# Down and output weights of a gated delta-rule and expert layer: a few large transfers in the opening instead of two pieces per head

## What was changed

The 30 `late` steps leave SyncE's list with their waits. In their place come nine transfers in the opening, behind the beta broadcasts of heads 0 and 1 and ahead of the weights of head 2: five for the down weights (four, four, four and one tiles, and the short 14th tile, 96 rows, on its own) and four for the output weights (four heads, 512 KB, each). The counts that the readers wait for change with them. No other engine's list changes.

```diff
--- before.py
+++ after.py
@@ -38,9 +38,8 @@
 REST = FALL - (FM - 1) * P
 TURN = 3
 TURNS_LEFT = 3
-EXPERT_LOADS = 4 * HK + FM
-HEAD_LOADS = 2
-WO_LOADS = H
+EXPERT_LOADS = 4 * HK + -(-(FM - 1) // 4) + 1
+WO_LOADS = 4
 PARTS = 1
 BETA_PARTS = 1
 EARLY_CHUNKS = TURN * TURNS_LEFT
@@ -168,11 +167,11 @@
 POOL_ENDING = """
     f_sum:11 tree:11 f_sum:12 tree:12 f_sum:13 tree:13 f_sum:14 tree:14 f_sum:15 tree:15"""
 SP_OPENING = """
-    load:2 beta.0:2 spread_u:0 load:3 beta.0:3 spread_q:0 late.0:0 spread_u:1 late.1:0 load:4"""
+    load:2 beta.0:2 spread_u:0 load:3 beta.0:3 spread_q:0 spread_u:1 load:4"""
 SP_ORDER = """
-    beta.0@3 spread_q@0 late.0@0 spread_u@1 late.1@0 load@4"""
+    beta.0@3 spread_q@0 spread_u@1 load@4"""
 SP_ENDING = """
-    beta.0:15 spread_q:12 late.0:12 spread_u:13 late.1:12 spread_q:13 late.0:13 spread_u:14 late.1:13 spread_q:14 sel:0 late.0:14 spread_u:15 late.1:14 spread_q:15"""
+    beta.0:15 spread_q:12 spread_u:13 spread_q:13 spread_u:14 spread_q:14 sel:0 spread_u:15 spread_q:15"""
 
 
 def run(order, slots, steps):
@@ -489,15 +488,13 @@
                     load_beta(n, i)
             wo_by_head = wo.rearrange("(h p) n -> p h n", p=P)
 
-            def load_late(n, i):
-
-                at = HEAD_LOADS * n + i
-                sp.wait_ge(s.err_filled, NT * n + 2 * (i + 1))
-                if at < FM:
-                    sp.dma_start(k.down_w[0:min(P, FALL - at * P), at, :], down_t[at * P:min((at + 1) * P, FALL), :]
-                                 ).then_inc(k.weights_loaded, 16)
-                else:
-                    sp.dma_start(k.wo_s[:, at - FM, :], wo_by_head[:, at - FM, :]).then_inc(k.wo_loaded, 16)
+            whole = down_t[0:(FM - 1) * P, :].rearrange("(m p) n -> p m n", p=P)
+            for m in range(0, FM - 1, 4):
+                sp.dma_start(k.down_w[:, m:min(m + 4, FM - 1), :], whole[:, m:min(m + 4, FM - 1), :]
+                             ).then_inc(k.weights_loaded, 16)
+            sp.dma_start(k.down_w[0:REST, FM - 1, :], down_t[(FM - 1) * P:FALL, :]).then_inc(k.weights_loaded, 16)
+            for h in range(0, H, H // WO_LOADS):
+                sp.dma_start(k.wo_s[:, h:h + H // WO_LOADS, :], wo_by_head[:, h:h + H // WO_LOADS, :]).then_inc(k.wo_loaded, 16)
 
             def spread_queries(n):
 
@@ -527,7 +524,7 @@
                 sp.wait_ge(s.f_proj, H)
                 sp.dma_start(sel[:, 0:FROUT * P], expert_sel_d).then_inc(s.sel_loaded, 16)
 
-            steps = dict(load=load_weights, sel=load_sel, beta=load_beta, late=load_late, spread_q=spread_queries, spread_u=spread_inverse)
+            steps = dict(load=load_weights, sel=load_sel, beta=load_beta, spread_q=spread_queries, spread_u=spread_inverse)
             walk(SP_OPENING, steps)
             run(SP_ORDER, SLOTS, steps)
             walk(SP_ENDING, steps)
```

## The program it belongs to

```python
xn = _layernorm(x, axis=-1)
# attention, per head: q, k, v = xn @ Wq, Wk, Wv, normed, convolved over 4 tokens, silu
def step(Sst, inp):
    qt, kt, vt, gt, bt = inp
    Sst = Sst * jnp.exp(gt)[..., :, None]
    err = vt - jnp.einsum('bhk,bhkv->bhv', kt, Sst)
    Sst = Sst + bt[..., None, None] * kt[..., :, None] * err[..., None, :]
    ot = jnp.einsum('bhk,bhkv->bhv', qt, Sst)
    return (Sst, ot)
...
out = (normed * jax.nn.sigmoid(gate)).reshape(b, s, -1)
s = jnp.einsum('bse,ed->bsd', out, Wo)
# experts: g = silu(xn @ Wg), u = xn @ Wu, out_e = (g * u) @ Wd, weighted and summed, plus the shared one
g = _silu(_L0_ffn_ref(xn, ...))
x = x + s * g
```

## Where the time went without the edit

| | |
|---|---|
| Time, median of 3 runs | 498.98 us (496.33 to 503.12) |
| Profiled execution, its own time | 494.53 us |
| Its span (slowest core, core 3) | 492.6 us; all cores 484.5 to 492.6 us |
| Busy: TensorE matmul / VectorE / ScalarE / GpSimd | 448.3 / 353.8 / 342.2 / 74.3 us (91 / 72 / 69 / 15%) |
| DMA traffic | 24.34 MB, 49 GB/s on average |

### One profiled run, no edit

The page is one execution under the profiler, slowest core; times in us unless marked ns, Lnnn a source line. Parts: engine busy times, 40 slices in busy tenths (PEclk is TensorE's granted clock), DMA queues, the critical chain, the costliest instruction groups (busy, mean ns, idle before and its releaser), DMA issues. The chain is left out here.

```text
span 492.6 us, 22904 instructions; the slowest of 8 cores (484.5 to 492.6 us)
## 1 busy us (share of the span) xinstructions
PE 448.3 (91%) x9388; PEld 310.8 (63%) x9388; DVE 353.8 (72%) x995; ACT 342.2 (69%) x834; POOL 74.3 (15%) x138
## 2 busy tenths in 40 slices
PE   1847999999999999999999999999889989899997
PEld 1424666766666666666666666676666667666886
DVE  2486779797988889897979797979687865343100
ACT  2556688878797979797989888887759651564100
POOL 2030303031212213030303030302030210000000
PEclk9979699999999999999999999999889977998999
DMA  5842021221202020302030303022101010000000
GB/s 124 218 170 69 11 75 29 69 63 35 75 23 83 15 83 15 83 16 89 6 94 4 94 9 89 19 80 57 39 3 30 3 34 4 17 2 25 1 11 12
DMA packets 26042, 24.34 MB, mean 49 GB/s; under 512 B 15315, under 2 KB 20787, under 8 KB 25939
## 3 DMA queue, kind: packets, MB, share of 16 engines
q1 hardware_dynamic: 25939, 22.87, 16.7%
HBM read 21.49 MB, written 0.29 MB: 44 GB/s over the span
## 5 line engine op out<-in xcount | busy, mean ns | idle before, releaser
L1305 DVE TENSOR_TENSOR KB<-KB,tree 128x256 f32<-128x256 f32 (+1 forms) x112 | 46.5, 415 | 24.6 <-PE pair_p L703 15.8
L550 POOL TENSOR_TENSOR f_fix<-f_series,f_pos 128x512 f32<-128x512 f32 x16 | 20.4, 1274 | 269.7 <-DVE f_series L1243 269.7
L560 POOL TENSOR_TENSOR tree<-tree 128x384 f32<-128x384 f32 (+2 forms) x96 | 47.9, 499 | 44.3 <-ACT tree L994 38.0
L1316 DVE TENSOR_TENSOR KQ<-KQ,tree 128x384 f32<-128x384 f32 x96 | 52.5, 547 | 0.0
L756 PEld LDWEIGHTS solve_p<-T,pairT 32*32 32x32 f32 x2048 | 23.3, 110 | 30.8 <-issue 18.8
L639 PE MATMUL proj<-xnT,weights 128*128 128x512 f32 x64 | 37.2, 664 | 5.4 <-DVE acc_k L1229 5.4
L1075 ACT ACTIVATE X<-solve_p 128x64 f32<-128x64 f32 (+1 forms) x96 | 25.1, 261 | 23.7 <-PE solve_p L756 16.6
L654 PE MATMUL fv_p<-xnT,weights 128*128 128x512 f32 x64 | 37.9, 682 | 1.0 <-DVE f_series L1243 1.0
L1229 DVE SCALAR_TENSOR_TENSOR acc_v<-fv_p,par,acc_v 128x511 f32<-128x511 f32 (+2 forms) x48 | 35.7, 745 | 1.0
L1229 DVE SCALAR_TENSOR_TENSOR acc_k<-proj,par,acc_k 128x511 f32<-128x511 f32 (+2 forms) x48 | 35.5, 740 | 0.2
L703 PEld LDWEIGHTS pair_p<-KQ,KB 128*32 128x32 f32 x2048 | 23.5, 114 | 17.2 <-issue 11.5
(11 more groups left out here) (199 smaller groups left out, 1105.0 us busy)
## 6 DMA issues: line engine op xcount, KB each, us to landing
weights<-in_wh SPq DMA_DIRECT2D x16, 512.0 KB, 4.0
betaT<-beta_scratch SPq DMA_DIRECT2D x16, 256.0 KB, 3.6
wo_s<-in_wo SPq DMA_DIRECT2D x16, 128.0 KB, 2.4
gate_w<-in_gate_t SPq DMA_DIRECT2D x4, 440.0 KB, 9.7
up_w<-in_up_t SPq DMA_DIRECT2D x4, 440.0 KB, 10.6
down_w<-in_down_t SPq DMA_DIRECT2D x13, 128.0 KB, 2.8
AqT<-Aq_blocks SPq DMA_DIRECT2D x64, 8.0 KB, 2.3
V_tok<-in_x SPq DMA_DIRECT2D x1, 512.0 KB, 5.1
```

The source lines that it names most:

```text
L560: pool.tensor_tensor(decays(n, l + 1).unsqueeze(2), of[:, :, 0:1], of[:, :, 1:2], ALU.mult).then_inc(s.tree_step, 1)
L1305: dve.tensor_tensor(early, early, of[:, 0:last // (2 * L), 1:2].broadcast_to([P, last // (2 * L), L]), ALU.mult).then_inc(s.decay_step, 1)
L1316: dve.tensor_tensor(late, late, of[:, :, 0:1].broadcast_to([P, (KQT * P - first) // (2 * L), L]), ALU.mult).then_inc(s.decay_step, 1)
```

## On the chip

Slower: a run takes 1.4% more time than it did.

The kernel takes 505.49 us (median of 20 runs) against 498.11 us before (20 runs): ratio 1.0136, 95% interval 1.0099 to 1.0173, so about 6.8 us slower. That is outside the forecast range, whose top was 503.0 us, though still within the 2% that had the chance of 0.92.

A forecast was written before the change was run, and what follows sets the result against it. The prediction took TensorE, busy for 91% of the span, to bound the kernel. With 0 us lost and 0 to 1 us gained, it held no change likeliest: 498.5 us, between 494.5 and 503.0 us.

The forecast's parts named there:

- Removed waits are worth nothing: SyncE's queue: 28.7 us in 8 waits for output-weight pieces, time before the next inverse spread anyway, counted 0 us on TensorE's path.
- The burst takes 16.5 us and head 2's weights land in time: Opening: 3.9 MB at 237 GB/s, over at 48 us; head 2's weights land at 52 us, 9 us before first use.
- The strongest rival named: Opening: bulk at 103 GB/s takes 38 us, TensorE stands still 12 us, time 511 us; slower by over 2%: chance 0.05.
- the list of ways: SyncE's queue: the change can act only by freeing that queue or holding up something behind the new bulk.
- Sum: 0 us lost: Whole kernel: 0 us lost, 0 to 1 us gained from fewer transfers beside the heads.

## Looking back

### Why the prediction was wrong

It forecast no change (498.5 us, between 494.5 and 503.0 us); measured were 505.49 us against 498.11 us, ratio 1.0136.

**The main cause.** The nine transfers put 3.9 MB on the DMA engines at once. TensorE's own code comes through the DMA engines too, 16 KB at a time, and two of these code transfers fall due while the burst runs and begin late. At two places, 126 pairs of weight load and matmul apart, TensorE stands still 4.6 us in sum on the mean of the cores instead of 1.1 us, and after that it runs with 25.7 us of low clock in the stretch of 25 to 85 us instead of 12.7 us. Together this makes 7.2 us at the second inverse spread (the copy that spreads head 1's inverse, at 88.0 us instead of 80.8 us), and 7.1 us of it are still there at the tenth. Without the transfers, with the last matmuls reading other tiles in their place and all else as in the changed kernel, it took 498.4 us, ratio 1.0024 (0.9981 to 1.0067). With 48 instructions added ahead in TensorE's program, both stops moved by exactly 24 pairs of weight load and matmul: they belong to the code. With the same burst moved to head 6 the same happened there, 3.9 us of stops, 6.8 us of low clock where the kernel before has none, and 6.7 us of time.

**The split between stop and clock** is read from means of traces of one execution each: 3.5 us of the 7.2 us are the longer stops, 3.7 us the rest. The same bytes in thirty small transfers at the place of the burst bear it out: there the stops were 2.3 us instead of 4.6 us with nearly the same low clock (24.8 us), and the second inverse spread came 4.9 us late, again 3.7 us more than the longer stops make. The kernel before has low stretches too, on single cores up to 17 us in the opening, so the clock's part is a mean over cores, and no run isolates it from the stops.

**Removed waits are worth nothing: right.** The prediction put 0 us on the waits that leave SyncE's list (28.7 us in eight waits for the output weights alone). Without any of the 30 pieces and without the burst the ratio was 1.0024 (0.9981 to 1.0067): no gain that shows.

**The burst takes 16.5 us and head 2's weights land in time: right in what it decides, off in the details.** The forecast had the burst over at 48 us, by the rate of the gate weights, 237 GB/s, and head 2's weights landed at 52 us. On core 5 the last of the burst landed at 52.4 us, 20.6 us after the first issue (189 GB/s), and head 2's weights at 55.2 us: issuing the nine transfers held SyncE for 10.7 us, and then 12.5 us passed to the landing. They were first read at 70.15 us.

**The strongest rival named was the wrong one.** It was that the burst, in rows of 1 KB, might move at 103 GB/s and head 2's weights come late, for 511 us. The rate was well above that, as just said, and with head 2's weights issued ahead of the burst the loss stayed (ratio 1.0144, 1.0035 to 1.0253).

**The step that failed** is the list of ways: "So it can act in two ways: by freeing that queue, or by holding up something behind the new bulk", and from it "Sum: 0 us lost". Only SyncE's own list was searched for what a transfer can delay. There is a third way, through the DMA engines to TensorE's code, and where the sum had 0 us lost it cost 7.2 us. The page of the kernel before had a sign of it: its third part lists 76 transfers, 1.25 MB in all, on a queue "instruction", beside the data in the 16 DMA engines. Its timeline had a stop of 1.25 us marked "issue" before a matmul at 47.8 us, 1.5 us behind the end of one such transfer: TensorE already waited for its code there, with idle DMA engines. In the runs that had the burst over that moment, this stop or the one before it grew.

**What stays open.** The wait lies ahead of the code transfer and not in it: on the mean of the cores it begins 4.5 us after TensorE's last restart instead of 1.9 us, and lasts about 1 us as before. Why it waits for several microseconds rather than for one packet isn't shown, nor whether it waits for the DMA engines or for the memory behind them. The Trainium skill, "DMA: Bandwidth & Descriptors", section "Queues, rings and completion order", says that each engine takes its queues in turn, packet by packet; by that rule alone the wait would be short, and the stop of 5.6 us here does not fit it without a further step that no run isolates. Two cores stopped for 2.0 us at the first place with no burst at all, so not every stop there is the burst's. And with one large transfer per head the ratio was 1.0086 (1.0033 to 1.0139), of which the stops found explain only a part.

### What to carry to other kernels

TensorE reads its code all the time in this kernel, 76 blocks of 16 KB through the DMA engines that also move the data. Its "issue" stops that broke a run of equal instructions, and stood a fixed number of instructions apart, were waits for such a block. Before bulk transfers are pulled together, look in the DMA view for the instruction queue and in the timeline for such stops; here 30 transfers of 128 KB spaced out cost nothing that shows, and the same bytes at once cost 7 us. A single transfer of 512 KB per head still met a code block on some cores (four stopped for 1.2 to 2.0 us at one place). The price of the longer stops was 1.7 to 2 times their length here, since TensorE was granted the low clock behind most of them.

### What the runs showed of the hardware that was not expected

- TensorE restarts 1.3 to 1.6 us after its code transfer has landed: so it was for every stop over 0.7 us at the two places, on all cores of both kernels. A stop that waits for code shows no releaser in the timeline, but it can be told by this landing.
- SyncE needs 0.33 us to issue a transfer of 512 KB with the engines free (as in the head loop), but 1.2 us each in the burst (4.94 us for four), and 8.66 us for four output-weight transfers when the burst was issued behind head 2's weights.
- GpSimd's large memsets (3.08 and 3.50 us) held up VectorE's scaling of the input, four instructions that took 9.00 us instead of 2.11 us (core 4; all eight cores show it). A fill that was meant as a neutral stand-in for the transfers made the first inverse spread as late, 7.0 us, as the burst made the second.
